# Head products and a weight maximum among the routing's products, row transposes in the expert blocks

## The edit

The order of work changes, on all engines that take part; nothing is computed otherwise. Two of three steps of the m1 products come right behind the ranks, with the second half of the keys and values behind them and around "perm"; the third step and all n1T steps come before the blocks. The two transposes of normalised rows go into blocks 0 and 1. VectorE reads the weights' maximum before the weight fetches, and computes the scales between them. ScalarE's copies follow, and its centring of a later weight goes into block 2, with another scratch tile.

```diff
@@ bank_keys @@
-    t += [("lnT", "L0f", b) for b in range(B)]
     s.append("rank")
-    s += [("kv1", 1, i) for i in range(3)]
-    s += ["perm", ("maxT", "w")]
-    s += [("m1", i + h) for i in range(PAIRS) for h in (0, PAIRS)]
+    s += [("m1", i + h) for i in range(2) for h in (0, PAIRS)]
+    s += [("kv1", 1, 0), ("kv1", 1, 1), "perm", ("kv1", 1, 2), ("maxT", "w")]
+    s += [("m1", 2), ("m1", 2 + PAIRS), ("n1T", 0), ("n1T", PAIRS)]
     s += [("all", "w"), "kv2", "k3"]
+    s += [("n1T", i + h) for i in range(1, PAIRS) for h in (0, PAIRS)]
     t.append(("xgT", 0))
     for j in range(NB):
...
-        if j < PAIRS:
-            s += [("n1T", j), ("n1T", j + PAIRS)]
+        if j < B:
+            t.append(("lnT", "L0f", j))
@@ block.scalar @@
             keys_values_1(0)
-            for b in range(B):
-                late_rows("L0f", b)
-            keys_values_1(1)
-            for b in range(B):
-                transposed("L0f", b)
+            late_rows("L0f", 0)
+            copy_heads("m1", m1, 0, 1)
+            late_rows("L0f", 1)
+            copy_heads("m1", m1, 1, 2)
+            keys_values_1(1, 0, 2)
             act.wait_ge(gap_ready, 1)
             act.activation(tw[:, 1, :], tw[:, 0, :], ACT.Exp).then_inc(gap_exp, 1)
+            keys_values_1(1, 2, 3)
             load_table(1, ACT.Silu)
-            copy_heads("m1", m1, 0, PAIRS)
+            copy_heads("m1", m1, 2, PAIRS)
+            copy_heads("n1T", nT, 0, 1)
...
+            copy_heads("n1T", nT, 1, 2)
...
             group(0)
+            copy_heads("n1T", nT, 2, PAIRS)
...
-                if j < PAIRS:
-                    copy_heads("n1T", nT, j, j + 1)
+                if j < B:
+                    transposed("L0f", j)
+                elif j < PAIRS:
+                    less_mean_2()
@@ block.tensor @@
             pe.wait_ge(*loaded("l1x"))
-            keys_values_1(1)
-            for b in range(B):
-                transpose_rows("L0f", b)
+            pe.wait_ge(wq1_ready, 2)
+            per_head("m1", 0, wqT1, 0, 2)
+            keys_values_1(1, 0, 2)
...
+                if k == 0:
+                    keys_values_1(1, 2, 3)
             ins.then_inc(S.full("perm"), 1)
...
             columns_up("w", wstat[:, 0:2])
-            pe.wait_ge(wq1_ready, 2)
-            per_head("m1", 0, wqT1, 0, PAIRS)
+            per_head("m1", 0, wqT1, 2, PAIRS)
+            per_head("n1T", 1, wo1, 0, 1)
             spread("w", wmax[:, 1:3])
...
+            per_head("n1T", 1, wo1, 1, 2)
+            group(0)
+            per_head("n1T", 1, wo1, 2, PAIRS)
             pe.wait_ge(*loaded("shared"))
-            group(0)
             for j in range(NB):
                 block_up(j)
...
-                if j < PAIRS:
-                    per_head("n1T", 1, wo1, j, j + 1)
+                if j < B:
+                    transpose_rows("L0f", j)
@@ block.vector @@
             dve.wait_ge(*loaded("experts"))
-            for j in range(NW):
-                fetch_weights(j)
+            weight_maximum()
+            fetch_weights(0)
+            fetch_weights(1)
+            weight_scales()
+            fetch_weights(2)
+            fetch_weights(3)
```

More of the change, by code:

```diff
@@ L115, in bank_keys @@
             t.append(("xgT", j // 2 + 1))
-        if j < PAIRS:
-            s += [("n1T", j), ("n1T", j + PAIRS)]
-        elif j < PAIRS + B * len(TCH):
+        if j < B:
+            t.append(("lnT", "L0f", j))
+        elif PAIRS <= j < PAIRS + B * len(TCH):
             t.append(("n1", (j - PAIRS) // len(TCH), (j - PAIRS) % len(TCH)))
-        elif j < PAIRS + B * len(TCH) + C:
+        elif PAIRS <= j < PAIRS + B * len(TCH) + C:
             s.append(("sh", 0, j - PAIRS - B * len(TCH)))
-        elif j < PAIRS + B * len(TCH) + C + TB:
+        elif PAIRS <= j < PAIRS + B * len(TCH) + C + TB:
             o.append(("shy", 0, j - PAIRS - B * len(TCH) - C))
@@ L694, in _, with keys_values_1 @@
             load_table(0, ACT.Exp)
-            def keys_values_1(w):
-                for i in range(3):
+            def keys_values_1(w, first=0, last=3):
+                for i in range(first, last):
                     n = min(3, NK1 - 3 * i)
@@ L754, in _, with less_mean_2 @@
             act.activation(k3T[:, :], S.bank("k3")[:, 0:B * R], ACT.Identity, bias=b3x[:, 1:2]).then_inc(S.free("k3"), 1)
[L755 to L758, removed]
+            copy_heads("n1T", nT, 1, 2)
+            def less_mean_2():
+                act.activation(att_all[:, HR:HR + D], w2x[:, 0, :], ACT.Copy, scale=-1.0 / D,
+                               accum_out=wq2_less[:, :]).then_inc(wq2_ready, 1)
+                act.wait_ge(wq2_ready, 1)
+                act.activation(w2x[:, 0, :], w2x[:, 0, :], ACT.Identity, bias=wq2_less[:, 0:1]).then_inc(wq2_ready, 1)
             def shared_silu(b, c):
@@ L1645, in weight_stats, with weight_maximum @@
                 ins.then_inc(wstat_ready, 1)
-            def weight_quantise():
+            def weight_maximum():
                 key = ("maxT", "w")
@@ L1651, in weight_quantise, with weight_scales @@
                 dve.tensor_scalar(wmax[:, 1:3], ident[0:2, 0:2], wmax[:, 0:1], None, ALU.mult).then_inc(S.free(key), 1)
+            def weight_scales():
                 key = ("all", "w")
@@ L1661, in weight_quantise @@
                 step(dve.reciprocal(wsc[:, 17:20], wsc[:, 14:17]))
+            def weight_quantise():
                 for i, w in enumerate((fw1[:, :], flat(fw2))):
```

## The program it belongs to

```python
x = x + jnp.tanh(g_xattn[0]) * _L0_xattn_ref(_layernorm(x), ctx_1024, ...)   # 77 context rows
x = x + jnp.tanh(g_ffn[0]) * _L0_ffn_ref(_layernorm(x), ...)     # shared expert + top 2 of 8 routed experts
x = x + jnp.tanh(g_xattn[1]) * _L1_xattn_ref(_layernorm(x), ctx_1024, Wq, Wk, Wv, Wo)   # 16 heads of 64
x = x + jnp.tanh(g_ffn[1]) * _L1_ffn_ref(_layernorm(x), w1, b1, w2, b2)   # weights quantised by their maximum
...
# per head h of the first 16-head layer, what the kernel precomputes from the context alone:
#   m1[h] = Wq[:, h] @ (ctx @ Wk[:, h]).T        n1[h] = (ctx @ Wv[:, h]) @ Wo[h, :]
```

## Baseline

| what | value |
|---|---|
| time, median of 3 runs | 323.56 us (320.38 to 329.03) |
| the profiled execution: time, span | 319.99 us, 318.2 us |
| TensorE matmul busy | 268.3 us (84%) |
| VectorE busy | 224.8 us (71%) |
| ScalarE busy | 150.1 us (47%) |
| GpSimd busy | 122.1 us (38%) |
| chain that ended last, by engine | PE 44%, DVE 36%, issue 7%, ACT 6% |

### Its profile

One profiled execution on the slowest core, in us unless ns is written; L12 is line 12 of the kernel. 1 busy time (PEld: TensorE's weight loads), 2 busy tenths in 40 slices (PEclk: granted clock), 3 DMA queues, 4 the chain that ended last, 5 costly groups with the idle time before them and its releaser, 6 DMA issues.

```text
span 318.2 us, 5335 instructions
## 1 busy us (share of the span) xinstructions
PE 268.3 (84%) x1873; PEld 198.8 (62%) x1876; DVE 224.8 (71%) x615; ACT 150.1 (47%) x310; POOL 122.1 (38%) x124
## 2 busy tenths in 40 slices
PE   3989974899999998979998977998899668669885
PEld 1559864799889976537687832654567433445464
DVE  3758685724334547999997657999999769987531
ACT  1253291664532335635456268333655744733531
POOL 7500206747777660444255210116553511402100
PEclk9997795999999999999999998599999998999999
DMA  6998041111113114094000200000000000000011
GB/s 189 359 393 328 1 134 33 45 33 41 52 49 50 45 34 140 7 364 159 2 0 2 67 0 0 2 0 0 2 1 2 3 0 0 2 1 0 0 29 39
DMA packets 15687, 20.76 MB, mean 65 GB/s; under 512 B 3328, under 2 KB 10190, under 8 KB 15662
## 3 DMA queue, kind: packets, MB, share of 16 engines
q1 hardware_dynamic: 13748, 17.25, 15.7%
q0 software_dynamic: 1536, 3.02, 4.0%
q10 hardware_dynamic: 378, 0.16, 0.2%
HBM read 17.35 MB, written 3.08 MB: 64 GB/s over the span
## 4 chain that ended last, share of the span: by engine, by line
PE 44%; DVE 36%; issue 7%; ACT 6%; DMA 3%; POOL 2%; ACTq 0%; DVEq 0%; SPq 0%; another core or an unknown queue 0%
DVE pmax L1812 7%; PE bank L1204 7%; DVE psums L1818 7%; PE bank L1212 6%; DVE pr L1813 5%; PE bank L1008 3%; PE bank L1451 2%; PE bank L1043 2%; PE bank L1442 2%; PE bank L1286 2%; DVE att_all L1813 2%; PE bank L988 2%; DVE hmax L1890 2%; ACT pr L822 2%; PE bank L961 1%
## 5 line engine op out<-in xcount | busy, mean ns | idle before, releaser
L561 POOL TENSOR_TENSOR rstd<-var,minus_half 128x4 f32<-128x4 f32 x15 | 15.5, 1035 | 78.2 <-DVE var L1530 49.0
L588 POOL TENSOR_TENSOR pr<-pr,psums 128x1232 f32<-128x1232 f32 x12 | 27.0, 2248 | 35.5 <-DVE psums L1820 35.5
L599 POOL DMA_INDIRECT pr<-lnd,source x23 | 24.1, 1048 | 19.9 <-DVE source L1739 13.2
L612 POOL DMA_INDIRECT yt<-acc,back x23 | 26.0, 1131 | 13.8 <-DVE acc L1793 8.6
L663 ACT ACTIVATE prT<-bank 128x512 f32<-128x512 f32 (+1 forms) x48 | 21.9, 483 | 17.9 <-PE bank L988 17.7
L777 ACT ACTIVATE prT<-bank 128x512 f32<-128x512 f32 x23 | 13.8, 598 | 29.2 <-PE bank L1204 29.0
L1812 DVE TENSOR_REDUCE pmax<-bank 128x6 f32<-128x462 f32 (+1 forms) x48 | 26.9, 560 | 0.3 <-PE bank L1267 0.2
L988 PE MATMUL bank<-ident,pr 128*128 128x128 f32 (+1 forms) x140 | 21.4, 279 | 6.5 <-POOL pr L588 4.1
L1008 PE MATMUL bank<-onesb,identb 128*128 128x512 bf16 x85 | 25.9, 438 | 0.3 <-ACT wkv L887 0.3
L822 ACT ACTIVATE pr<-pr,rstd 128x1232 f32<-128x1232 f32 x12 | 15.9, 1321 | 21.1 <-DVE pr L1813 21.1
L988 PEld LDWEIGHTS bank<-ident,pr 128*128 128x128 f32 (+1 forms) x140 | 15.5, 139 | 11.7 <-POOL pr L588 7.1
(11 more groups left out here) (361 smaller groups left out, 636.9 us busy)
## 6 DMA issues: line engine op xcount, KB each, us to landing
experts<-in_w SPq DMA_DIRECT2D x4, 1024.0 KB, 12.2
experts<-in_w SPq DMA_DIRECT2D x2, 2048.0 KB
lnd<-ln SPq DMA_DIRECT2D x4, 256.0 KB, 2.7
experts<-yt SPq DMA_DIRECT2D x4, 256.0 KB, 3.6
x<-in_x SPq DMA_DIRECT2D x2, 256.0 KB, 3.6
wkv<-in_wk SPq DMA_DIRECT2D x1, 512.0 KB, 6.9
wkv<-in_wv SPq DMA_DIRECT2D x1, 512.0 KB, 7.1
wqT<-in_wqT SPq DMA_DIRECT2D x1, 512.0 KB, 7.6
```

Source lines behind the costliest of these rows:

```text
L588: pool.tensor_tensor(v, v, psums[:, n % 4, 1, :].unsqueeze(2).to_broadcast([P, H, R]), ALU.mult).then_inc(p_ready, 1)
L599: pool.indirect_dma_start(out=xs[:, j % NX, :], out_offset=None, in_=lnd, in_offset=bass.IndirectOffsetOnAxis(ap=source[:, j:j + 1], axis= ...
L612: pool.indirect_dma_start(out=yt, out_offset=bass.IndirectOffsetOnAxis(ap=back[:, j:j + 1], axis=0), in_=ysb[:, j % 4, :], in_offset=None) ...
```

## A guess before measuring

GpSimd's gathers and scatters cap TensorE's 6.1 us sum at some 6 us, less about 1 us for later rows: 5 us off 320 to 323 us, predicted 317.5 us, range 312.5 to 323.5.

## Timing with the edit

Run time went down by 2.6%.

The changed kernel took 318.70 us (median of 10 runs, 312.66 to 320.13) against 323.74 us (median of 10, 320.12 to 330.00) for the kernel before. The ratio is 0.9742, with a 95% interval of 0.9678 to 0.9805. The changed kernel's executions fall into two groups (312.66 to 313.95 us, and 318.46 to 320.13 at a lower mean clock), and the ratio leaves the slow runs of both kernels out, so it is further from 1 than the ratio of the two medians, 0.9844. The profiled executions took 319.99 us before and 313.82 us after.

The account below looks back on a forecast made before the run.

Parts of the forecast that it names:

- the sum: TensorE's gain: 4.3 us of wait plus 1.8 us from the blocks, 6.1 us, less perhaps 0.5 us for moved products.
- a freed bank: Before the last 20 first head products: TensorE's 4.28 us wait for the weight maxima's bank should nearly vanish.
- lighter blocks: Expert blocks: 32 second-set instructions leave, about 2.7 us; two batches of four row transposes enter, 0.9 us overlapped.
- The cost of the moved products: Ahead of the blocks: products moved forward into gaps already there cost perhaps 0.5 us again.
- GpSimd's cap: Gathers and scatters: earlier blocks can use up GpSimd's stops, some 6 us in all, less the first gather's delay.
- about 1 us off for the gathers' start: Before the first gather: ScalarE's split row scalings store the second half's rows about 1 us later.
- The way to the other side: In the blocks: gathers 3 us late, TensorE waits, its clock drops, 328 us; slower by over 2% given 0.06.

## Review

### Why the prediction was right, and which terms were not

The prediction gave 317.5 us, about 5 us less than before; the median is 318.70 us, 5.0 less. The changed kernel was traced twice, in executions of 313.82 and 313.30 us. The stretch from the first rank product to the read-back of the scattered rows took 80.77 us before, 75.59 in the first trace and 73.88 in the second. That the 5 us came out so exactly is partly luck: by the ratios of two comparisons, 0.9742 and 0.9844, the gain is about 8 and about 5 us, and in the first trace two errors of the sum, told below, offset each other. The mechanism, a freed bank and lighter blocks with GpSimd as the limit, was the right one.

**The main cause is the PSUM bank that the weights' maximum held.** TensorE stood still for 4.28 us ahead of the blocks because VectorE read that bank only behind four weight fetches. With the maximum put ahead of the fetches in the old kernel, and nothing else, the wait fell to 0.34 us and the stretch took 75.82 and 75.70 us in two traces: 5.0 and 5.1 of the change's 5.2 to 6.9 us. With the maximum put back in the new kernel a wait of 3.63 us returned and the stretch took 80.26 us: only 0.5 us was left. By whole times the early maximum's own share is smaller, about half: timed beside each other, it ran at 0.9909 [0.9844, 0.9973] of the old kernel and the whole change at 0.9844 [0.9781, 0.9907], and the lowest times were 2.5 and 5.5 us under the old kernel's. The profile calls such a wait "issue"; that it was a bank was read from the program's ring of four banks and from the time of the read. The Trainium skill (Trainium Kernel Development and Optimization, Best Practices) says that consistent bubbles can mean that SBUF or PSUM ran out; here it was a single wait of 4.28 us for a PSUM bank, not a repeated one.

**The blocks get lighter, as predicted.** The sum was 2.7 us of per-head products out of the blocks and 0.9 of transposes in, 1.8 net. From the first up product to the last copied result the blocks went from 117.09 - 59.75 = 57.34 us to 110.86 - 55.92 = 54.94, 2.4 less; in the second trace to 110.25 - 54.41 = 55.84, 1.5 less. With these products put back into the blocks the stretch took 77.67 us, 2.1 more than in the first trace: the blocks began 2.8 us sooner, after 2.47 us of waiting for the first gathered rows, but lasted 4.9 us longer, in part at a lower clock.

**The cost of the moved products was right at full clock and too small at half.** The prediction took them to fit into gaps at a cost of perhaps 0.5 us. With the second head products (n1T) back in the blocks, the blocks started 13.93 us after the first rank product, held by the gathered rows and the weights; with them ahead of the blocks it was 14.11 us in the second trace, where the clock was full and they took 2.92 us. So they cost 0.2 us there. In the first trace the clock was 0.50 from 48 to 54 us, they took 4.49 us, and the blocks started after 16.73 us. The sum had no term for the clock that the products meet. So the start of the blocks moved by 2.8 us in the first trace and by 19.50 - 14.11 = 5.4 us in the second.

**GpSimd's cap was reached in one trace of the two.** The prediction held the gain to some 6 us, the stops in GpSimd's row of gathers and scatters. From the first gather to the last scatter this row took 118.42 - 49.01 = 69.41 us before; its stops, beyond the 0.30 us that lie between any two, add up to 6.8. The stop of 3.90 us before the first scatter shrank to 0.30, as foreseen. In the first trace the row took 112.19 - 47.94 = 64.25 us, with stops of up to 1.41 us still left among the last scatters: there TensorE was the limit. In the second it took 111.57 - 49.05 = 62.52 us with one stop of 0.73 us left, and its gathers and scatters were themselves the chain of work that ended last from 67.45 to 97.89 us. The 6.9 us that it lost are the whole gain of that trace's stretch. So the cap exists, and it is nearer 7 us than 6.

**The rows were not late.** The prediction took about 1 us off for the gathers' start, because ScalarE's row scalings are now split by copies of products. The second half was scaled later, by 0.6 us counted from the first rank product. But the first gather came 8.76 us after that product before and 8.75 after, 0.83 and 0.84 us behind VectorE's write of the list of source rows. In all eight traces here it came 8.74 to 8.76 us after; the profile names the source list in some of them and the stored rows in others. This 1 us that was not lost, and the dearer products of the first trace, are the two errors that offset each other. The way to the other side, gathers 3 us late and 328 us, did not happen.

**What stays open.** The kernel before was traced once, with its half-clock spell just around the wait (0.50 from 48 to 54 us). How much of the 4.28 us and of the slow products behind it would be there at full clock was not measured, so the split of the stretch between the early maximum (5.0 us) and the moved products (0.2 to 1.9 us) holds only to within the clock's effect. Why the early maximum's share is smaller by whole times is open as well: in its two traces 199.3 and 199.4 us passed behind the read-back, where the code is the same, against 197.2 before.

### What to carry to other kernels

A wait that the profile puts down to "issue" on TensorE is worth checking against the ring of banks: which key had the bank before, which engine frees it, and what that engine does first. One small reduction moved ahead of 2.9 us of copies, with the address load in front of them, gave 5.0 of the 5.2 to 6.9 us that a re-ordering of three engines' programs gave in its stretch, and without it the re-ordering gave 0.5 us. Where whole times scatter by several microseconds, compare one stretch between two events of the program too, and look at the clock inside it: the same kernel's stretch took 75.59 us with a slow spell and 73.88 without.

### What the runs showed of the hardware

The granted clock falls at times that differ between executions of the same code, and that moves events by as much as this change does. In the stretch from 20 to 36 us, where all kernels here run the same program, two traces of the old kernel with only the maximum moved ahead had a mean clock of 0.57 where both traces of the changed kernel had 0.89, and the ranks came at 44.5 instead of 39.2 and 40.3 us. Windows of TensorE's busy time and clock (stretch, us; busy time of PE, PEld, DVE, ACT, POOL; clock; DMA), first the old kernel with the maximum moved ahead:

```profile
20.00:36.00 16.00, 15.26 (x68) 13.06 (x67) 7.63 (x19) 6.19 (x31) 0.00 (x0) 0.57 0.68 267
```

then the changed kernel, in its first trace:

```profile
20.00:36.00 16.00, 15.10 (x100) 12.75 (x100) 11.91 (x49) 7.32 (x33) 2.24 (x4) 0.89 0.68 267
36.00:46.00 10.00, 8.82 (x97) 7.72 (x97) 8.03 (x35) 7.70 (x19) 0.18 (x1) 1.00 0.33 95
46.00:54.00 8.00, 7.15 (x43) 6.25 (x42) 5.33 (x18) 4.10 (x9) 4.84 (x5) 0.58 0.20 48
```

and in its second:

```profile
36.00:46.00 10.00, 8.90 (x83) 8.34 (x82) 6.94 (x33) 6.59 (x16) 0.00 (x0) 0.83 0.15 43
46.00:54.00 8.00, 6.49 (x69) 5.13 (x65) 6.04 (x19) 6.24 (x15) 4.04 (x4) 1.00 0.36 99
```

From 46 to 54 us the same kernel had 0.58 once, close to the lower level of 1.2 GHz (0.50), and 1.00 once, 2.4 GHz; the slow spell came behind 10 us at 1.00 in which TensorE was busy for 8.82 us. Idle products in the waits ahead of it went with a full clock too, in one trace that began like the two with the spell; but the clock was also full once without them, so no run here shows that they hold it. The Trainium skill (TensorE: Matmul & The Clock Gate, Part 1) says of the slow products at a kernel's start that their number varies from run to run of the same kernel; these traces show the like in the middle of one, with 4.49 and 2.92 us for the same 32 instructions.
